# Subtracting the softmax maxima of a whole pair of key tiles on VectorE, in every fourth pair

**Profiler page.** One profiled execution on the slowest core, in us unless ns is written; L12 is line 12 of the kernel. 1 busy time (PEld: TensorE's weight loads), 2 busy tenths in 40 slices (PEclk: granted clock), 3 DMA queues, 4 the chain that ended last, 5 costly groups with the idle time before them and its releaser, 6 DMA issues. The chain is left out here.

```text
span 2188.4 us, 25972 instructions
## 1 busy us (share of the span) xinstructions
PE 2109.7 (96%) x9766; PEld 1721.1 (79%) x9766; DVE 1413.4 (65%) x1834; ACT 1153.1 (53%) x1451; POOL 761.8 (35%) x364
## 2 busy tenths in 40 slices
PE   7999999999999999999999999999999997898789
PEld 6888888888888888788888888888888875676567
DVE  5344344584233222699999999999999986454754
ACT  3222223362111111588888888888888884242642
POOL 1111111110000000366767767677667765300000
PEclk9999999999999999999999999999999998999799
DMA  5444444686454544304040222213040301292232
GB/s 173 135 142 122 139 135 153 202 301 220 144 195 145 165 146 131 142 10 183 20 183 20 102 91 85 118 47 156 10 183 20 141 40 68 75 335 101 89 62 96
DMA packets 174966, 274.98 MB, mean 126 GB/s; under 512 B 24560, under 2 KB 131312, under 8 KB 169744
## 3 DMA queue, kind: packets, MB, share of 16 engines
q1 hardware_dynamic: 174864, 273.62, 36.6%
HBM read 184.47 MB, written 89.13 MB: 125 GB/s over the span
## 5 line engine op out<-in xcount | busy, mean ns | idle before, releaser
L1132 POOL TENSOR_TENSOR probs_sums<-probs_sums,probs_copies 128x1024 f32<-128x1024 f32 x256 | 621.6, 2428 | 694.3 <-ACT probs_copies L1260 652.0
L520 PE MATMUL psum<-wkv_part,key_rowsT_part 128*128 128x512 f32 x3264 | 758.1, 391 | 11.3 <-DVE wkv_part L753 11.3
L520 PEld LDWEIGHTS psum<-wkv_part,key_rowsT_part 128*128 128x128 f32 x3264 | 611.9, 188 | 137.8 <-issue 10.1
L1202 PE MATMUL psum<-probs_part,values 128*128 128x512 f32 x1632 | 439.2, 395 | 0.6 <-DVE probs_part L1321 0.6
L187 DVE TENSOR_REDUCE maxima<-psum 128x1 f32<-128x512 f32 (+1 forms) x544 | 367.4, 686 | 55.2 <-PE psum L179 54.2
L1247 ACT ACTIVATE psum<-psum 128x1024 f32<-128x1024 f32 x326 | 277.8, 867 | 179.7 <-DVE psum L1316 179.7
L1202 PEld LDWEIGHTS psum<-probs_part,values 128*128 128x128 f32 x1632 | 305.0, 188 | 71.0 <-issue 7.8
L1175 PE MATMUL psum<-queries,keysT_hi 128*128 128x512 f32 x1088 | 338.8, 393 | 11.1 <-DVE probs_copies L1335 8.7
L1321 DVE TENSOR_TENSOR probs_part<-psum,probs_part 128x1024 fp32r<-128x1024 f32 x326 | 334.0, 1038 | 2.5 <-ACT probs_part L1267 1.7
L1267 ACT ACTIVATE probs_part<-psum 128x1024 fp32r<-128x1024 f32 x326 | 281.5, 885 | 0.4
L1260 ACT ACTIVATE probs_copies<-psum 128x1024 f32<-128x1024 f32 (+1 forms) x288 | 249.5, 884 | 7.7
(11 more groups left out here) (168 smaller groups left out, 1727.6 us busy)
## 6 DMA issues: line engine op xcount, KB each, us to landing
k_scratch<-q_part SPq DMA_DIRECT2D x68, 512.0 KB, 4.3
key_rows<-in_ctxT SPq DMA_DIRECT2D x64, 512.0 KB, 5.5
keysT_hi<-k_scratch SPq DMA_DIRECT2D x8, 2176.0 KB, 11.1
v_scratch<-w_raw SPq DMA_DIRECT2D x17, 1024.0 KB, 5.1
v_scratch<-v_out SPq DMA_DIRECT2D x17, 1024.0 KB, 5.1
values<-v_scratch SPq DMA_DIRECT2D x8, 2048.0 KB, 8.8
wo_raw<-in_Wo SPq DMA_DIRECT2D x16, 1024.0 KB, 6.9
values<-v_scratch SPq DMA_DIRECT2D x7, 2304.0 KB, 8.2
```

Of the source, the lines that this page charges most:

```text
L520: mm = eng.matmul(ps[:, bank + half, :], rowsT[s][:, par, k, :], w_part[m][:, k, half * BANK:(half + 1) * BANK], start=(k == 0 and n == 0) ...
L1132: eng.tensor_tensor(sums[:, u % 2, :, :], sums[:, u % 2, :, :], copies[:, adds(u, s) % 2, :, :], ALU.add).then_inc(s_add, 1)
L1202: mm = eng.matmul(ps[:, O_BANK, :], values[:, 2 * s + t, v, :], probs[p][:, n % 3, t, :], start=(s == 0 and t == 0 and i == 0), stop=(s == ...
```

**Timings so far.**

| what | value |
|---|---|
| median of 3 runs | 2189.09 us (2188.06 to 2189.57) |
| the profiled execution's own time | 2190.21 us |
| span of its trace | 2188.4 us |
| mean granted TensorE clock | 0.985 |
| TensorE (PE) busy | 2109.7 us, 96%, 9766 matmuls |
| VectorE (DVE) busy | 1413.4 us, 65% |
| ScalarE (ACT) busy | 1153.1 us, 53% |
| GpSimd (POOL) busy | 761.8 us, 35% |

**Task.**

```python
# 32 heads of 128, 8 key/value heads (4 query heads share one), 4352 keys
scores = jnp.einsum('bhgqd,bhkd->bhgqk', qg, k) * scale
probs = jax.nn.softmax(scores.astype(jnp.float32), axis=-1).astype(q.dtype)
out = jnp.einsum('bhgqk,bhkd->bhgqd', probs, v)
```

**Change tried.** Where `s % 4 == 3` (pairs 3, 7, 11 and 15 of a unit) the fourth matmul of the first tile is left out, the last of its three products ends the accumulation, and VectorE subtracts from both tiles: in one instruction over two neighbouring banks, or in two where the banks are not neighbours. In the other pairs nothing changes.

```diff
+    def by_products(s, t):
+        return t == 0 and s % 4 != 3
...
                 for i, (k, q) in enumerate(PASSES):
                     mm = eng.matmul(ps[:, bank, :], (keysT_hi[u // 2 % 2], keysT_lo)[k][:, at], queries[:, u % 3, q, :],
-                                    start=(i == 0), stop=(t == 1 and i == 2))
-                if t == 0:
+                                    start=(i == 0), stop=(not by_products(s, t) and i == 2))
+                if by_products(s, t):
                     if s == 0:
                         eng.wait_ge(s_spike, u + 1)
                     spread_maxima(u, bank, False)
-                else:
+                if t == 1:
                     mm.then_inc(s_s, 1)
...
             def less_maxima(u, s):
                 n = STEPS * u + s
-                bank = (2 * n + 1) % 5
                 eng.wait_ge(s_s, n + 1)
...
-                eng.tensor_tensor(ps[:, bank, :], ps[:, bank, :], minus_rows[:, u % 2, :], ALU.add).then_inc(s_less, 1)
+                parts = [((2 * n + 1) % 5,)] if by_products(s, 0) else [range(b.start, b.stop) for b, tiles in pair_parts(n)]
+                for banks in parts:
+                    at, count = slice(banks[0], banks[0] + len(banks)), len(banks)
+                    ins = eng.tensor_tensor(ps[:, at, :], ps[:, at, :],
+                                            minus_rows[:, u % 2, :].unsqueeze(1).broadcast_to([P, count, BANK]), ALU.add)
+                ins.then_inc(s_less, 1)
```

**Outcome.** The edit hardly moved the run time (+0.48%).

| what | before | after |
|---|---|---|
| median | 2188.57 us (6 runs) | 2198.51 us (2197.74 to 2201.52, 6 runs) |
| ratio | 1 | 1.0048, 95% interval 1.0035 to 1.0061 |
| span of the trace | 2188.4 us | 2196.9 us |
| matmuls | 9766 | 9702 |
| VectorE (DVE) busy | 1413.4 us | 1444.1 us |

The account below looks back on a forecast made before the run. TensorE was taken to bound the attention: 14.4 us saved in matmuls, less 5 us of new stall from VectorE's added 34 us, leaving 9 us: 2189 - 9 = 2180 us, range 2173 to 2191 us.

Parts of the forecast that it names:

- TensorE bounds the attention, at one matmul each 0.225 us: In the attention: TensorE is busy for the whole 100 us at full clock, 445 matmuls, one every 0.225 us.
- The 64 matmuls are worth 14.4 us: On TensorE: one matmul fewer in 4 of 17 pairs of 16 units, 64 x 0.225 = 14.4 us saved.
- VectorE gets about 34 us more: On VectorE: wider subtractions add 0.52 us for neighbouring banks, 0.61 us for wrapped pairs, together about 34 us.
- On average VectorE still has room, so little will stall: VectorE, per unit: about 3.5 us idle, less 2.1 us for the change and 0.9 us for TensorE's shorter unit; fits.
- 53.7 us: Length of one attention unit, from which about 3.5 us of VectorE idle time was taken.
- 0.3 to 0.6 us: Gaps on VectorE in the steps between changed ones, in which it was to catch up.
- 0.08 us of new stall for each changed pair, 5 us in all: Changed pairs: delays not all absorbed, estimated at 0.08 us of new stall each, 5 us, leaving 9 us of gain.
- The counter-case: VectorE's waits stay, TensorE's saving is lost; half of the 34 us stalling gives 2192 us; chance of slower 0.14.

**Why the prediction was wrong.**

(The attention has 16 units of 17 steps; a step is the work of one pair of key tiles, so step 7 is that of pair 7. In every step VectorE subtracts maxima, makes the low halves of the probabilities, which TensorE waits for, and reduces the "maxima products" that TensorE computes for the next unit.)

The kernel became slower, by 9.9 us (2188.57 to 2198.51 us, ratio 1.0048, interval 1.0035 to 1.0061), where 9 us faster was forecast. **The main cause: two of the four changed pairs of a unit, 7 and 15, stand where TensorE has no slack towards VectorE, and the longer subtraction there costs TensorE more than the matmul it saves.** With only pairs 7 and 15 changed the kernel took 2197.6 us; with only pairs 3 and 11 changed, 2186.7 us; the kernel before, on the same chip, 2187.6 us. Both halves leave out 32 matmuls and lengthen 32 subtractions.

- *TensorE bounds the attention, at one matmul each 0.225 us.* Right: where the saving came through, in steps 3 and 15, the step became 0.23 us shorter. The Trainium skill ("TensorE: Matmul & The Clock Gate", section "Back-to-back issue gap") gives about 216 ns as the isolated gap of a 512-column matmul at 2.4 GHz and about 131 ns as the sustained one. The trace, at a granted clock of 1.00, the upper of the two levels, has 100 us / 445 = 225 ns in a stream with a weight load for each matmul, so the first is near and the second does not hold here.
- *The 64 matmuls are worth 14.4 us.* Wrong by half. With the matmuls left out and VectorE's work left as it was (the maxima then stay on the first tile of these pairs), the kernel was only 6.3 us faster than before. In steps 7 and 11 TensorE comes, right after the place of the matmul, to a maxima product whose bank VectorE's reduction still has to free; it waited there before the change (with step 9, 7.1 us of waits between 1050 and 1700 us), and a matmul saved ahead of a wait lengthens the wait: from 0.28 to 0.51 us in one unit's step 7.
- *VectorE gets about 34 us more.* Right: its busy time rose by 30.7 us, and the wide subtraction takes 1233 ns against 696 ns. The Trainium skill ("VectorE: DVE Perf Modes", section "The TRN2 errata — SBUF-src ops pay a fixed extra latency per instruction") gives (N + 151) / 0.96 ns for an fp32 addition of two tensors, 691 ns at 512 elements; an estimate from it for 1024 elements is 1224 ns. The trace agrees within 1%.
- *On average VectorE still has room, so little will stall.* The first half was right, and the second did not follow. (The unit also lasts 60.3 us, not the 53.7 us that I wrote, and of the gaps of "0.3 to 0.6 us" the rows show two, of 0.24 and 0.60 us.) VectorE did shrink its idle time, its waits for maxima products going from 38.8 to 15.4 us in that stretch, and yet TensorE's waits for VectorE went from 7.1 to 24.2 us. What counts is the slack between one instruction of VectorE and the matmul that needs it, and that was at zero in places.
- *0.08 us of new stall for each changed pair, 5 us in all: the step that failed.* It was a size without a row behind it, the same for every place. Against a saving of 0.225 us each, the traces show, by pair: pair 3 loses 0.05 us; pair 11 loses 0.28 us (its own 0.23 us to the reduction's wait, and 0.05 us in step 12); pair 7 loses 0.56 us (the same 0.23 us, then 0.05 us in step 8 and 0.27 us in step 9); pair 15 loses 0.47 us in step 16. That is 1.36 us a unit or 0.34 us for each pair, four times the estimate, and 0.46 us more than the four matmuls are worth (0.90 us). Of the 1.36 us, 0.46 us is the saving that steps 7 and 11 did not get with VectorE's work unchanged either; the other 0.9 us is what the longer subtractions cost, 0.22 us for each pair on average, and 0.79 us of it lies around pairs 7 and 15. In time: with the matmuls left out alone the kernel was 6.3 us faster, with the longer subtractions as well 9.9 us slower, so these cost some 16 us and not 5 us.
- *Why step 16:* step 15 has one maxima product instead of two and step 16 has none ahead of its second scores, so there are only ten matmuls, 2.25 us, between the scores of pair 15 and the next scores that need the low halves queued behind pair 15's subtraction. Before, that load already started 0.05 us after the low halves' end, the distance of a load that is held; in the steps behind pairs 3, 7 and 11 the distance was 0.46 us or more. In step 16, 0.5 to 0.6 us more of subtraction became 0.47 us of waiting; in steps 4, 8 and 12 it became 0.05 us. With VectorE's subtraction left short, step 16 lost 0.03 us.
- *Why steps 7, 9 and 11:* steps 6, 8 and 10 hold a third maxima product and its reduction, where most have two. With these moved to steps 5, 9 and 13 the unchanged kernel took 2188.6 us, no difference, and the changed one 2186.5 us instead of 2198.5 us (a unit 59.99 us instead of 60.75 us). VectorE's total work was the same in both (1444.1 and 1443.1 us busy). Laid over the unchanged kernel with the same move, steps 7 and 11 gave back their 0.23 us each and step 9 lost nothing.
- *The counter-case, that VectorE's waits stay and the 34 us come on top, half of them as stall, 2192 us:* its side was right and its mechanism was not. VectorE's waits did not stay; TensorE's grew. And where the added work stood in pairs 3, 4, 11 or 12 it cost the next step only 0.03 to 0.06 us.

Not settled: the 1.5 us that the last unit adds (VectorE makes copies there as well), and the 0.8 us of the first, were seen in the steps and not taken apart. The attempt at four better places (pairs 2, 4, 12 and 14) gave 2187.0 us where I had expected 2177 us: two of the places were no better, although their own steps looked long or quiet. By its steps a unit became 0.26 us shorter there, and 0.30 us shorter in the change with the third reductions moved, yet both medians are within 1.1 us of the kernel before, and both intervals include no change: neither is shown to be faster.

**What to carry to other kernels.**

An engine's mean idle time does not say that work may be moved to it: look at each instruction that the bounding engine waits for, behind the new work, and measure how long before its need it is done (in the trace: the end of the low halves against the start of the weight load that needs them, where 0.05 us here meant a load that was held, and 0.46 us was room). Work that is taken from the bounding engine just ahead of a place where it already waits is worth nothing, and such places can be read from the waits before the change, even when they add up to only 7 us in 650. When the same change is made at several points of a period, lay the two traces over each other step by step and time the points in halves: the sum can hide a gain beside a loss.

**What the runs showed of the hardware.**

A weight load that was held up shows again in the next matmul. The matmul behind a held load is followed by the next one after 0.337 us on average instead of 0.225 us (steps 7, 9, 11 and 16 after the change). In step 7 the load starts at 1283.76, together with its matmul's record, which is 0.50 us long instead of 0.39 us, and the next matmul starts at 1284.10. The reading, not tested apart, is that this load was not done beside an earlier matmul, as the others are.

The idle time before a held load is not what TensorE loses. In step 16 after the change it is 0.62 us on average, but the matmul starts 0.36 us later than at the usual pitch and the next one another 0.11 us later: 0.47 us, by which the step grew. In the same step before the change the load stood idle for 0.07 us, and the two distances together grew by about 0.01 us. Loads run some 0.2 us ahead of their matmuls in these traces, which hides that much.

Back-to-back VectorE instructions overlap in the records: the narrow subtraction lasts 0.70 us and the next instruction starts 0.61 us after it. Costs have to be taken from starts here, as on TensorE.
